# Splitting the gate products of a top-4 expert layer into groups of two batches, and parting the transposes around them

## The chip, the cores and the metric

One Trainium2 chip, one of its cores. The time is the device time of one execution in microseconds (us); the figure for a kernel is the median of its timed executions. A trace of one further execution shows what each engine did: PE is TensorE (PEld its weight loads), DVE is VectorE, ACT is ScalarE, POOL is GpSimd, SP is SyncE, which issues most transfers.

## The reference

A post-norm decoder layer on x of shape 8 x 128 x 256 (batch, position, channel), in float32:

```
x = layernorm(x + attention(x))        # 16 heads of 16, each projection W x + b + 0.5 A B x
x = layernorm(x + long_conv(x, ctx))   # kv = v * ctx over all pairs (i, j) of 8 channels in each of 16 heads
                                       # y = causal convolution of kv along the positions + skip * kv
                                       # out_j = sum over i of y_ij * ctx_i
x = layernorm(x + experts(x))          # gate = x @ wg (8 experts); softmax over the top 4
                                       # out = sum over the top 4 of weight_e * (w2_e @ relu(w1_e @ x))
```

The value that the weights multiply in the last line is 1 + gs - gs of the softmax, so that the experts' weights are 1 up to rounding. The gate decides which experts count.

## The kernel before

Everything stays in SBUF. The kernel runs three stages one after another, and its five engines each have a program of their own, written out by hand; semaphores order them against each other. What stands in an engine's program runs in that order.

**The convolution** runs over heads of channels, twice 16: `k` = 0 to 15 for batches 0 to 3 (half 0), 16 to 31 for batches 4 to 7 (half 1). For each, POOL forms the products `kv` (`products`), PE multiplies them by two Toeplitz blocks (`convolve(k, slot)`, L1151, two float32 products of 512 and 256 columns, each in two passes), and DVE multiplies by the context (`query`, L779) and sums over i (`gather`, L788). Four PSUM banks take turns (`CONV_BUFS`), so `convolve(k)` waits for the query of k-4.

**The second norm.** The sums, channels by positions, are turned to rows by four 128 x 128 transposes for each pair of batches (`turn_mix(pair)`, L1232); DVE adds them to the residual (`x2_sum`, L884), and after statistics and norm `turn_x2(n)` (L1240) transposes the rows of half `n` back. ACT copies them out twice (`x2T` and a rounded `x2T_hi`, L377), and POOL forms the difference `x2T_lo` (`split_x2T`, L600), one instruction for each pair of batches; each adds one to the semaphore `x2T_split`.

**The experts** run over pairs of batches `p` = 0 to 3 and experts `e` = 0 to 7, count k = 8p + e. `hidden(p, e)` (L1286) is six products of 256 columns (two chunks of channels, three products for the high and low parts, L1282 to L1284); ACT applies the relu twice (L399), POOL forms the low part (`split_hidden`, L607); `expert(p, e)` (L1298) is six products again, and DVE adds them with the token's weight (`combine`, L966). `hidden` runs two experts ahead (`AHEAD`). `expert(k)` waits for the split k and for `combine` of k-4.

**The gate** of a half is `gate_rows(n)` (L1250): for each of four batches four products whose stationary operand is 128 x 128 of x2T and whose moving operand is only 16 or 8 columns wide, all into one bank. One signal, `gate_done`, follows the last. DVE then sums and shifts (`gate_order`, L914 to L918), POOL forms all differences (`gates_apart`, L615), DVE ranks (`gate_rank`, `gate_soft`, `gate_weight`, L925 to L956). In POOL's program `gates_apart(0)` stands ahead of `split_hidden(0)`; `gates_apart(1)`, six small instructions of a root and an offset (L466 to L625) and then `split_hidden` of k = 16 follow each other. In DVE's program `gate_order(1)` stands behind `combine(1, 5)` and ahead of `combine(1, 6)`; the rest of the second gate, `combine(1, 7)`, `combine(2, 0)` and statistics (L661 to L671) follow. ACT waits for these statistics with `log_variance` (L299) ahead of the relu of k = 21, for which `hidden(2, 7)` waits.

Of the kernel before, what the change touches and what calls it, by code (L numbers as in the profile page):

```python
# [22 lines left out]
S = 128  # L23
D = 256
C = D // 128
# [7 lines left out]
NH = 16  # L33
CH = S // NH
E, TOP, HID = 8, 4, 128
# [5 lines left out]
HB = B // HALVES  # L41
CONV_BUFS = 4
# [9 lines left out]
AHEAD = 2  # L52
# [7 lines left out]
def program(nc, x, xT, ctx_rows, ctx_cols, WT, lora_mats, bqk, bvo, skip_bias, toep, ffnT, wgT, consts, out):  # L60
    with ExitStack() as stack:
        def sb(name, shape, dt=F32):
            return stack.enter_context(nc.sbuf_tensor(name, shape, dt))

        def sem(name):
            return stack.enter_context(nc.semaphore(name))
# [17 lines left out]
        wg_parts = sb("wg_parts", [128, C, 2, E], F32R)  # L84
# [45 lines left out]
        x2T_hi = sb("x2T_hi", [128, C, B * S], F32R)  # L130
        x2T_lo = sb("x2T_lo", [128, C, B * S], F32R)
# [23 lines left out]
        ps_gates = ps_expert[3], ps_turn[0]  # L155
# [32 lines left out]
        kv_ready, conv_done, z_ready, mixT_ready = sem("kv_ready"), sem("conv_done"), sem("z_ready"), sem("mixT_ready")  # L188
        mix_done, x2_summed, x2_ready = sem("mix_done"), sem("x2_summed"), sem("x2_ready")

        x2T_done, x2T_ready, gate_done, gating, gate_exp = (
            sem("x2T_done"), sem("x2T_ready"), sem("gate_done"),
            sem("gating"), sem("gate_exp"))
        gate_apart = sem("gate_apart")
        w_hi_ready, w_lo_ready, x2T_split, h_split, skip_ready = (
            sem("w_hi_ready"), sem("w_lo_ready"), sem("x2T_split"), sem("h_split"), sem("skip_ready"))
# [8 lines left out]
        def w1(t, c, e):  # L205
            return t[:, c * E * HID + e * HID:c * E * HID + (e + 1) * HID]

        def w2(t, e):
            return t[:, C * E * HID + e * D:C * E * HID + (e + 1) * D]
# [824 lines left out]
        def _(pe):  # L1034
            mm = nc.tensor.matmul
# [115 lines left out]
            def convolve(k, slot, first=False):  # L1151
                pe.wait_ge(ld_toep[slot], 4 * (k - slot) + 16)
                pe.wait_ge(kv_ready, k + 1)
                if not first:
                    pe.wait_ge(z_ready, k - CONV_BUFS + 1)
                near, far = toep_sb[:, slot, 0], toep_sb[:, slot, 1]
                chunk = lambda t, c: t.rearrange("p (b c n) -> p b c n", b=HB, c=C)[:, :, c]
                mm(ps_conv[slot][:], near, kv[:, slot], start=True, stop=False)  # L1158
                mm(chunk(ps_conv[slot][:], 1), far, chunk(kv[:, slot], 0), start=False, stop=True).then_inc(conv_done, 1)  # L1159
# [21 lines left out]
            for n in range(CHUNKS):  # L1181
                b, c = n // C, n % C
# [49 lines left out]
            def turn_mix(pair):  # L1232

                for b in (2 * pair, 2 * pair + 1):
                    for c in range(C):
                        at = (b % 2) * D + c * 128
                        last = turn_block(ps_turn[b // 2 % 2][:, at:at + 128], mixT[:, b, c], ident)
                last.then_inc(mix_done, 1)

            def turn_x2(n):  # L1240

                for b in range(HB * n, HB * n + HB):
                    pe.wait_ge(x2_ready, b + 1)
                    for c in range(C):
                        at = (b % 2) * D + c * 128
                        last = turn_block(ps_turn[b // 2 % 2][:, at:at + 128], x2[:, b, c * 128:(c + 1) * 128], ident)
                    if b % 2:
                        last.then_inc(x2T_done, 1)

            def gate_rows(n):  # L1250
                pe.wait_ge(wg_lo_ready, 1)
                pe.wait_ge(x2T_split, 2 * n + 2)
                for q in range(HB):
                    tokens = slice((HB * n + q) * S, (HB * n + q + 1) * S)
                    at = 2 * E * q
                    whole = lambda c, start, stop: mm(ps_gates[n][:, at:at + 2 * E], x2T_hi[:, c, tokens],
                                                      wg_parts[:, c].rearrange("p t e -> p (t e)"), start=start, stop=stop)
                    whole(0, True, False)
                    for c in range(C):
                        mm(ps_gates[n][:, at:at + E], x2T_lo[:, c, tokens], wg_parts[:, c, 0], start=False, stop=False)  # L1260
                    last = whole(1, False, True)
                last.then_inc(gate_done, 1)

            for u in range(CONV_BUFS):
                convolve(NH + u, u)
# [1 line left out]
            pe.wait_ge(vT_ready, B)  # L1267
            pe.wait_ge(direct_ready, B)
            turn_mix(0)
            turn_mix(1)  # L1270
            with pe.Fori(CONV_BUFS, NH - 7, CONV_BUFS) as i:
                for u in range(CONV_BUFS):
                    convolve(NH + i + u, u)
            for u in range(CONV_BUFS):
# [4 lines left out]
            def passes(out, hi, lo, rhs_hi, rhs_lo, start, stop):  # L1279


                mm(out, lo, rhs_hi, start=start, stop=False)  # L1282
                mm(out, hi, rhs_lo, start=False, stop=False)  # L1283
                return mm(out, hi, rhs_hi, start=False, stop=stop)  # L1284

            def hidden(p, e, first=False):  # L1286
                k = E * p + e
                if e == 0:
                    pe.wait_ge(x2T_split, p + 1)
                if not first:  # L1290
                    pe.wait_ge(h_ready, 2 * k - 2)
                for c in range(C):
                    at = lambda t: t[:, c, bass.ds(2 * S * p, 2 * S)]
                    last = passes(ps_hidden[e % 2][:, 0:2 * S], w1(ffn_hi, c, e), w1(ffn_lo, c, e), at(x2T_hi), at(x2T_lo),
                                  c == 0, c == C - 1)
                last.then_inc(h_done, 1)

            def expert(p, e, first=False):  # L1298
                k = E * p + e
                pe.wait_ge(h_split, k + 1)  # L1300
                if not first:
                    pe.wait_ge(combined, 2 * (k - EXPERT_BUFS) + 2)
                for u in range(2):
                    at = lambda t: t[:, e % HID_BUFS, u * S:(u + 1) * S]
                    last = passes(ps_expert[e % EXPERT_BUFS][:, u * D:(u + 1) * D], at(hT_hi), at(hT_lo), w2(ffn_hi, e),
                                  w2(ffn_lo, e), True, True)
                last.then_inc(expert_done, 1)

            pe.wait_ge(w_lo_ready, W_PARTS)
            hidden(0, 0, True)  # L1310
            hidden(0, 1, True)
            pe.wait_ge(z_ready, 2 * NH - CONV_BUFS + 1)
            gate_rows(0)
            pe.wait_ge(mixT_ready, 2 * NH)
            pe.wait_ge(x2T_ready, 4)
            turn_mix(B // 4)
            turn_mix(B // 4 + 1)
            pe.wait_ge(z_ready, 2 * NH)

            def hidden_and_expert(p, e, first=False, last=False):  # L1320
                if not last or e + AHEAD < E:
                    hidden(p + (e + AHEAD) // E, (e + AHEAD) % E)
                expert(p + e // E, e % E, first)

            for e in range(E + 2):
                if e == 3:
                    pe.wait_ge(gating, 1)
                hidden_and_expert(0, e, e < EXPERT_BUFS)
            for e in range(2, E + 2):
                hidden_and_expert(1, e)  # L1330
                if e == 2:
                    turn_x2(1)
                if e == 5:
                    gate_rows(1)
            for e in range(2, E + 2):
                hidden_and_expert(2, e)
            for e in range(2, WHOLE):
# [78 lines left out]
```

## Time and profile before

| | us |
|---|---|
| median of three timed executions | 194.96 |
| lowest, highest | 194.03, 195.65 |
| the profiled execution | 193.53 |
| its span, first to last instruction | 191.5 |
| PE busy in the span | 180.1 (94%) |
| DVE busy | 151.8 (79%) |
| POOL busy | 123.7 (65%) |
| ACT busy | 109.9 (57%) |

The profiled execution is one of its own and 1.43 us below the median; 2.03 us of it lie outside the span. Busy time of PE counts overlapping products, whose ends are modelled, so the distance from one product's start to the next one's is the better measure of what a product costs. A timeline row merges neighbours of one kind ("x2") and gives the idle time ahead of it, and what ended that, in brackets.

### The profile page before, as it was taken

Reading aid. Unit: us, or ns where it says so; the run is one execution under the profiler, and the core shown is the slowest. Engines: PE = TensorE matmul, PEld = TensorE weight load, DVE = VectorE, ACT = ScalarE, POOL = GpSimd, SP = SyncE. Lnnn points to the kernel's source line nnn. Section 1 sums busy time; section 2 is a strip of 40 time slices with the busy share of each in tenths; the row PEclk is TensorE's granted clock in tenths of the full one; section 3 lists DMA queues with packets and bytes.
Section 4 is the critical chain, followed back from the end, with each engine's and each line's share of the span. In section 5 each row is a group of like instructions: output and inputs, shape, how many; then the busy total and the mean of one; then the engine's idle time right before and its main releaser. Section 6 shows DMA issues by size and latency. Waiting matters only on the chain.

```text
span 191.5 us, 4282 instructions
## 1 busy us (share of the span) xinstructions
PE 180.1 (94%) x1298; PEld 137.9 (72%) x1298; DVE 151.8 (79%) x356; ACT 109.9 (57%) x443; POOL 123.7 (65%) x183
## 2 busy tenths in 40 slices
PE   7899999999999999899999999899999999999960
PEld 7656677777777777556666665457999999989950
DVE  0464758688888888995899999999799965997883
ACT  3269889998989897853242000045345782645530
POOL 2034353649494949698889999897545567647540
PEclk9999999999999999999999999999999999999997
DMA  4699910300000003211133332310000000101011
GB/s 120 182 312 375 380 55 5 124 15 5 0 2 3 0 5 108 113 32 56 53 86 96 95 109 84 110 55 0 0 3 0 0 7 0 56 3 43 12 55 55
DMA packets 10868, 13.47 MB, mean 70 GB/s; under 512 B 1536, under 2 KB 9856, under 8 KB 10464
## 3 DMA queue, kind: packets, MB, share of 16 engines
q1 hardware_dynamic: 10208, 12.99, 21.3%
q10 hardware_dynamic: 640, 0.23, 0.5%
q8 instruction: 10, 0.16, 0.3%
q14 instruction: 10, 0.08, 0.2%
HBM read 12.17 MB, written 1.05 MB: 69 GB/s over the span
## 4 chain that ended last, share of the span: by engine, by line
PE 65%; DVE 19%; issue 6%; ACT 4%; POOL 3%; DVEq 2%; ACTq 0%; POOLq 0%
PE bank L1094 8%; PE bank L1102 7%; PE bank L1067 7%; DVE z L779 6%; PE bank L1282 6%; PE bank L1284 5%; PE bank L1283 5%; PE bank L1158 5%; DVE vT L788 5%; PE bank L1116 4%; PE bank L1137 3%; PE bank L1078 3%; ACT probs L278 2%; PE bank L1159 2%; PE bank L1041 2%
## 5 line engine op out<-in xcount | busy, mean ns | idle before, releaser
L278 ACT ACTIVATE probs<-bank,bound 128x128 f32<-128x128 f32 x128 | 45.6, 384 | 6.7 <-DVE bound L722 6.1
L1158 PE MATMUL bank<-kv,toep_sb 128*128 128x512 f32 x64 | 33.1, 598 | 0.8 <-DVE z L779 0.8
L493 POOL TENSOR_TENSOR kv<-vT,ctx_c 128x512 f32<-128x512 f32 (+1 forms) x32 | 33.4, 1070 | 0.0
L607 POOL TENSOR_TENSOR hT_lo<-probs,hT_hi 128x256 fp32r<-128x256 f32 x32 | 23.9, 755 | 14.3 <-ACT hT_hi L399 7.6
L447 POOL TENSOR_TENSOR kM<-kT,const_sb 128x512 f32<-128x512 f32 x15 | 15.8, 1053 | 24.7 <-ACT kT L270 24.7
L722 DVE TENSOR_REDUCE bound<-bank 128x4 f32<-128x512 f32 x32 | 20.6, 685 | 13.7 <-PE bank L1094 13.7
L278 ACT ACTIVATION_READ_ACCUMULATOR probs<-bank,bound 128x1 f32 x128 | 28.6, 223 | 0.0
L966 DVE SCALAR_TENSOR_TENSOR x_sb<-bank,weight,x_sb 128x256 f32<-128x256 f32 x58 | 24.4, 477 | 4.4 <-PE bank L1284 4.3
L1159 PEld LDWEIGHTS bank<-kv,toep_sb 128*128 128x128 f32 x64 | 12.2, 190 | 15.3 <-issue 15.3
L399 ACT ACTIVATE probs<-bank 128x256 f32<-128x256 f32 x32 | 12.2, 381 | 18.1 <-PE bank L1284 18.0
L779 DVE TENSOR_TENSOR z<-bank,ctx_c 128x512 f32<-128x512 f32 x32 | 21.2, 682 | 1.3 <-PE bank L1159 0.3
L788 DVE TENSOR_REDUCE vT<-z 128x64 f32<-128x512 f32 x32 | 20.8, 673 | 0.0
L299 ACT ACTIVATE logs<-nw_h 128x1 f32<-128x1 f32 (+2 forms) x14 | 3.3, 234 | 30.1 <-DVE nw_h L671 30.1
L1102 PE MATMUL bank<-const_sb,probs 128*128 128x128 f32 x128 | 19.8, 277 | 0.7 <-ACT probs L278 0.7
L1094 PE MATMUL bank<-kM,qT 64*128 64x512 f32 x64 | 18.1, 640 | 1.4 <-ACT kT L270 0.8
L1159 PE MATMUL bank<-kv,toep_sb 128*128 128x256 f32 x64 | 19.0, 379 | 0.0
L1282 PE MATMUL bank<-x2T_hi,ffn_lo 128*128 128x256 f32 x64 | 18.5, 290 | 0.3 <-ACT hT_hi L399 0.3
L1282 PE MATMUL bank<-ffn_hi,hT_lo 128*128 128x256 f32 x64 | 18.6, 290 | 0.2 <-issue 0.2
L1284 PE MATMUL bank<-ffn_hi,hT_hi 128*128 128x256 f32 x64 | 17.9, 280 | 0.0
L1283 PE MATMUL bank<-x2T_lo,ffn_hi 128*128 128x256 f32 x64 | 17.9, 280 | 0.0
L1283 PE MATMUL bank<-ffn_lo,hT_hi 128*128 128x256 f32 x64 | 17.9, 279 | 0.0
L1284 PE MATMUL bank<-x2T_hi,ffn_hi 128*128 128x256 f32 x64 | 17.8, 278 | 0.0
(121 smaller groups left out, 416.6 us busy)
## 6 DMA issues: line engine op xcount, KB each, us to landing
toep_sb<-in_toep SPq DMA_DIRECT2D x32, 128.0 KB, 2.0
ffn_sb<-in_ffnT SPq DMA_DIRECT2D x2, 1024.0 KB, 9.2
xT_sb<-in_xT SPq DMA_DIRECT2D x8, 128.0 KB, 6.1
x_sb<-in_x SPq DMA_DIRECT2D x1, 1024.0 KB, 8.3
ctx_r<-in_ctx_rows SPq DMA_DIRECT2D x1, 1024.0 KB, 10.3
ctx_c<-in_ctx_cols SPq DMA_DIRECT2D x1, 1024.0 KB, 11.9
out<-x SPq DMA_DIRECT2D x7, 128.0 KB, 1.7
w_sb<-in_WT SPq DMA_DIRECT2D x2, 256.0 KB, 4.1
```

What stands on the lines that cost most here:

```text
L278: ins = nc.scalar.activation(probs[:, c, t, r * S:(r + 1) * S], ps_heads[c][t][:, r * S:(r + 1) * S], ACT.Exp, bias=bound[:, c, t, r:r + 1 ...
L493: nc.gpsimd.tensor_tensor(kv[:, slot].rearrange("p (m j i) -> p m j i", i=CH, j=CH), at(vT).unsqueeze(2).to_broadcast(shape), at(ctx_c).un ...
L779: nc.vector.tensor_tensor(z[:, par % 2].rearrange("p (m j i) -> p m j i", i=CH, j=CH), ps_conv[par][:].rearrange("p (m j i) -> p m j i", i ...
L788: nc.vector.tensor_reduce(mixT[:, half(n), :, bass.ds(CH * h, CH)].rearrange("p b c i -> p (b c) i"), z[:, par % 2].rearrange("p (m j i) - ...
L966: nc.vector.scalar_tensor_tensor(out=row(x2, 2 * p + u), in0=ps_expert[e % EXPERT_BUFS][:, u * D:(u + 1) * D], scalar=row(weight, 2 * p + ...
L1094: mm(ps_heads[c][t][:], qT[rows, b % 2, c], kM[rows, b % 2, c].rearrange("p w s -> p (w s)"), start=True, stop=True).then_inc(scores_done, 1)
L1102: last = turn_block(ps_heads[c][t][:, r * S:(r + 1) * S], probs[:, c, t, r * S:(r + 1) * S], ident)
L1158: mm(ps_conv[slot][:], near, kv[:, slot], start=True, stop=False)
L1159: mm(chunk(ps_conv[slot][:], 1), far, chunk(kv[:, slot], 0), start=False, stop=True).then_inc(conv_done, 1)
L1282: mm(out, lo, rhs_hi, start=start, stop=False)
L1283: mm(out, hi, rhs_lo, start=False, stop=False)
L1284: return mm(out, hi, rhs_hi, start=False, stop=stop)
```

## The change

Three edits, all in PE's program; no other engine's program changes, and PE issues the same products into the same banks.

1. `gate_rows(n)` becomes `gate_rows(n, q)`, the four products of one batch. It waits for that pair's part of `x2T_split` only; the last batch gives `gate_done`. In half 0 the order hidden(0,0), hidden(0,1), gate 0 to 3 becomes hidden(0,0), gate 0 and 1, hidden(0,1), gate 2 and 3. In half 1 gate 0 to 3 behind expert(1,5) becomes gate 0 and 1 behind expert(1,5), hidden(2,0), gate 2 and 3, expert(1,6).
2. `turn_mix(0)`, `turn_mix(1)` are parted by the `convolve` block of k = 20; one round of a hardware loop is written out for it.
3. `turn_mix(2)`, `turn_mix(3)` are parted by hidden(0,2), which stood behind both.

```diff
-            def gate_rows(n):
+            def gate_rows(n, q):
+
                 pe.wait_ge(wg_lo_ready, 1)
-                pe.wait_ge(x2T_split, 2 * n + 2)
-                for q in range(HB):
-                    tokens = slice((HB * n + q) * S, (HB * n + q + 1) * S)
...
-                last.then_inc(gate_done, 1)
+                pe.wait_ge(x2T_split, 2 * n + q // 2 + 1)
+                tokens = slice((HB * n + q) * S, (HB * n + q + 1) * S)
...
+                if q == HB - 1:
+                    last.then_inc(gate_done, 1)
...
             turn_mix(0)
+            convolve(NH + CONV_BUFS, 0)
             turn_mix(1)
-            with pe.Fori(CONV_BUFS, NH - 7, CONV_BUFS) as i:
+            for u in range(1, CONV_BUFS):
+                convolve(NH + CONV_BUFS + u, u)
+            with pe.Fori(2 * CONV_BUFS, NH - 7, CONV_BUFS) as i:
                 for u in range(CONV_BUFS):
                     convolve(NH + i + u, u)
...
             hidden(0, 0, True)
+            pe.wait_ge(z_ready, 2 * NH - CONV_BUFS + 1)
+            gate_rows(0, 0)
+            gate_rows(0, 1)
             hidden(0, 1, True)
-            pe.wait_ge(z_ready, 2 * NH - CONV_BUFS + 1)
-            gate_rows(0)
+            gate_rows(0, 2)
+            gate_rows(0, 3)
             pe.wait_ge(mixT_ready, 2 * NH)
             pe.wait_ge(x2T_ready, 4)
             turn_mix(B // 4)
+            hidden(0, AHEAD)
             turn_mix(B // 4 + 1)
             pe.wait_ge(z_ready, 2 * NH)
+            expert(0, 0, True)
...
-            for e in range(E + 2):
+            for e in range(1, E + 2):
...
             for e in range(2, E + 2):
-                hidden_and_expert(1, e)
+                hidden(1 + (e + AHEAD) // E, (e + AHEAD) % E)
+                if e == 6:
+                    gate_rows(1, 2)
+                    gate_rows(1, 3)
+                expert(1 + e // E, e % E)
                 if e == 2:
                     turn_x2(1)
                 if e == 5:
-                    gate_rows(1)
+                    gate_rows(1, 0)
+                    gate_rows(1, 1)
```

## Rows read from the trace of the kernel before

**Rows 1.** The page's slices: granted clock of TensorE, tenths, 40 equal slices.

```profile
PEclk9999999999999999999999999999999999999997
```

**Rows 2.** Windows: stretch, its length, busy us (instructions) by engine, PEclk, DMA.

```profile
133.78:136.34 2.56, 2.56 (x27) 2.56 (x25) 1.54 (x5) 0.81 (x3) 0.37 (x1) 1.00 0.00 0
137.30:150.70 13.40, 13.36 (x114) 13.36 (x114) 12.70 (x42) 8.12 (x25) 6.70 (x9) 1.00 0.01 1
```

**Rows 3.** Chain that ended last, 108 to 186 us: start, us, what.

```profile
135.67 0.24 DVE gate L914
135.97 0.61 POOL apart L615
136.59 0.71 POOL hT_lo L607
137.34 0.39 PE bank L1282
...
161.73 0.88 DVE x_sb L966 x2
...
170.04 0.38 ACT hT_hi L399
170.47 0.39 PE bank L1282
```

**Rows 4.** Timeline of PE, the first transposes: start, us, line, operation [idle].

```profile
113.85 1.04 PE L1237 MATMUL bank<-const_sb,vT 128*128 128x128 f32 x8
114.72 1.02 PE L1158 MATMUL bank<-kv,toep_sb 128*128 128x512 f32 x2
...
116.02 1.02 PE L1158 MATMUL bank<-kv,toep_sb 128*128 128x512 f32 x2
```

**Rows 5.** Timeline of PE, first gate and what follows it.

```profile
133.78 0.17 PE L1256 MATMUL bank<-wg_parts,x2T_hi 128*128 128x16 f32 x1
133.81 0.36 PE L1260 MATMUL bank<-wg_parts,x2T_lo 128*128 128x8 f32 x2
...
135.49 1.09 PE L1237 MATMUL bank<-const_sb,vT 128*128 128x128 f32 x8
136.34 0.36 PE L1282 MATMUL bank<-x2T_hi,ffn_lo 128*128 128x256 f32 x1
136.54 0.28 PE L1283 MATMUL bank<-x2T_lo,ffn_hi 128*128 128x256 f32 x1
...
143.05 0.28 PE L1282 MATMUL bank<-ffn_hi,hT_lo 128*128 128x256 f32 x1
```

**Rows 6.** Timeline of PE, second gate and the experts behind it.

```profile
157.59 0.28 PE L1284 MATMUL bank<-ffn_hi,hT_hi 128*128 128x256 f32 x1
158.25 0.25 PE L1256 MATMUL bank<-wg_parts,x2T_hi 128*128 128x16 f32 x1 [0.38 <-POOL x2T_lo L600]
...
159.91 0.26 PE L1256 MATMUL bank<-wg_parts,x2T_hi 128*128 128x16 f32 x1
...
163.62 0.35 PE L1282 MATMUL bank<-ffn_hi,hT_lo 128*128 128x256 f32 x1
...
169.88 0.28 PE L1284 MATMUL bank<-ffn_hi,hT_hi 128*128 128x256 f32 x1
```

**Rows 7.** Timeline of DVE around the three edits.

```profile
116.52 1.40 DVE L884 TENSOR_TENSOR x_sb<-bank,x 128x256 f32<-128x256 f32 x4
...
136.56 1.40 DVE L884 TENSOR_TENSOR x_sb<-bank,x 128x256 f32<-128x256 f32 x4
...
141.61 0.86 DVE L966 SCALAR_TENSOR_TENSOR x_sb<-bank,weight,x_sb 128x256 f32<-128x256 f32 x2
...
160.68 0.48 DVE L918 TENSOR_TENSOR soft<-gate,top 128x32 f32<-128x32 f32 x1
```

**Rows 8.** Timeline of POOL around the second gate.

```profile
156.80 1.30 POOL L600 TENSOR_TENSOR x2T_lo<-kM,x2T_hi 128x512 fp32r<-128x512 f32 x1
...
162.60 0.94 POOL L607 TENSOR_TENSOR hT_lo<-probs,hT_hi 128x256 fp32r<-128x256 f32 x1
```

## What the change will do, predicted

> **What bounds the kernel now.** I read the page's slices first, then the chain of waits, then PE's timeline at the three places that the diff touches, and at each what DVE and POOL wait for. PE is busy from end to end, and its granted clock stands at the upper of its two levels, 2.4 GHz, in every slice until the last [rows 1]; so no part of this execution can be won back from the clock. In the experts PE has no gaps to speak of: 13.36 us busy of 13.40 [rows 2]. There an order of products can only win where PE stands still. The chain [rows 3] shows where that is: at 137.34 (expert(0,0) behind DVE's gate, POOL's differences and POOL's first split) and at 170.47 (hidden(2,7) behind ACT's relu, which waits for DVE's statistics, whose queue starts with the combine at 161.73). One gap is not on the chain but is in PE's timeline: 0.38 us at 158.25, where the second gate waits for POOL's second x2T_lo [rows 6].
>
> **The prices.** A product of 256 columns starts 0.117 us after the one before: four and a half experts of twelve products each take 163.62 to 169.88, 53 steps of 0.118, a few hundredths lost at the first [rows 6]. A gate product costs about as much although it has 16 or 8 columns: from 133.81 to 135.49 there are fifteen, 0.112 us each. Eight transposes take 135.49 to 136.34, 0.108 each [rows 5]. What a switch costs shows at both ends of the narrow run: the first gate product is followed after 0.03 us (133.78 to 133.81), so entering gains 0.08, and the first wide product behind the transposes lasts 0.20 (136.34 to 136.54), so leaving costs 0.08 [rows 5]. Sixteen gate products are 0.03 + 15 x 0.112 = 1.71 us in one run, and 2 x (0.03 + 7 x 0.112) + 0.08 = 1.71 in two parted by a hidden. I take a switch as free; the bound is that the gain at entry fails, 0.08 to 0.12 for each of four new runs.
>
> **Edit 2, the first transposes.** The same 1.29 us block (114.72 to 116.02) now stands between two runs of four transposes [rows 4]. The block of k = 20 starts 0.43 us earlier, the blocks behind it start when they did. `turn_mix(1)` ends one block later, near 116.2 instead of 114.9 us (113.85 + 1.04). DVE wants it for the third of four sums that begin at 116.52, 0.35 each, so at 117.2 [rows 7]: 1.0 us to spare. Transfers of Toeplitz blocks are released by the block of k = 20 only, 0.43 us sooner. Cost nothing; without that slack it would be at most one block, 1.29.
>
> **Edits 1 and 3 in half 0.** Before: hidden(0,0), hidden(0,1), gate, transposes, hidden(0,2), then expert(0,0) waits 0.2 us. The gate's last product is at the same place, 135.4 us, since as many products stand ahead of it. So `gate_done`, DVE's sum (135.67), POOL's differences (135.97) and its first split (136.59) keep their times, and expert(0,0) its start at 137.34 [rows 3]. hidden(0,2) moves from 136.34 to about 135.92 and the last four transposes from 135.92 to 136.7; they end near 137.25, and DVE's third sum, due at 136.56 + 0.66 = 137.22, may wait up to 0.1 us [rows 7]. Behind it stands the ranking and the first combine at 141.61, done at 142.47; expert(0,4), which waits for it, starts at 143.05 [rows 5]: 0.58 us of slack swallow that. The relu of hidden(0,1) comes 0.8 us later; its split is POOL's second, behind the one that starts at 136.59. Sum of the half: 0, bounds -0.1 to +0.12 (one unpaid switch ahead of `gate_done`).
>
> **Edit 1 in half 1.** Now the terms.
> (a) expert(1,5) frees PE at 157.59 + 0.12 = 157.71. Gate 0 and 1 need only the first x2T_lo, long there; 0.81 us to 158.52. hidden(2,0) takes 0.20 + 5 x 0.117 = 0.79 to 159.31. Gate 2 and 3 need the second x2T_lo, which ends at 158.10 [rows 8]; 0.81 to 160.12. The gap of 0.38 [rows 6] is gone. expert(1,6) ends at 160.91; before it ended at 160.02 + 0.79 + 0.71 = 161.52. PE is 0.6 us ahead.
> (b) `gate_done` is not earlier: its last product starts at 160.01 instead of 159.91 [rows 6], +0.10, because hidden(2,0) stands ahead of it.
> (c) POOL's queue hangs on (b): differences, six small instructions, then the split of k = 16 from 162.60 to 163.54 [rows 8], all 0.10 later. expert(2,0) started at 163.62 [rows 6], directly behind that split, and will start near 163.70. PE gets there at 163.0, so its 0.6 us are spent waiting at a new place: this is what is late next, and behind it on PE stand all later products. From there the pace is that of before: 163.62 to 169.88 + 0.12 = 170.00 is 6.38 us, so hidden(2,7) is reached at 170.08.
> (d) DVE gains. combine(1,6) started at 161.73 [rows 3], when expert(1,6) was done. Now that product is done by 161.1, and DVE is free after its gate work, 160.68 + 0.48 + 0.10 = 161.26 [rows 7]. So DVE's queue moves 0.47 us forward, with nothing in it that waits for PE; the second relu that hidden(2,7) waits for moves from 170.04 to 169.57, and with it its end, from 170.43 to 169.95 [rows 3].
> (e) hidden(2,7) starts at the later of 170.08 and 169.95, against 170.47: 0.39 us won, and 0.1 more because a product after a standstill lasts 0.39 us instead of 0.28 [rows 3, 6] and this one doesn't stand. Sum 0.5 us, bounds 0.1 (two unpaid switches and a slower split: 0.94 us here, 0.71 at 136.59 [rows 3, 8]) to 0.7. Behind it PE sets the pace to the end, so it stays.
>
> **A rule that speaks for more.** The stretch from 133.78 to 136.34 has 24 narrow products and transposes and no wide one, and the granted clock is 1.00 in it [rows 2]. The Trainium skill, TensorE: Matmul & The Clock Gate, Part 4 (PE-mode transpose), says that transposes do not count as work for the clock gate, and its Part 1 that the gate drops the array to half rate when the engine looks idle. By that rule parting them could protect the clock, and this trace doesn't show that it needs protection; the sum by the rule is that of rival C below, by the row it is the 0.5 us.
>
> **Forecast.** The profiled execution would take 193.53 - 0.5 = 193.0 us. The timed runs lie higher, by 1.43 at the median, and I keep that offset: 194.96 - 0.5 = 194.5 us, 0.25% faster, which a measurement of this kernel can't tell from no change (about 1%, 1.95 us). Its own range is 194.2 to 194.9 by the terms, and half a microsecond more on each side for the scatter of the medians. Chance 0.55.
>
> **Rivals.**
> A. The gain doesn't arrive: DVE's queue doesn't start earlier, or another wait holds the statistics. For it: PE's 0.6 us are lost again by (c), and 0.47 hang on one place in DVE's order. Against it: in that queue no row after 161.73 waits for PE. Time 195.0 (193.5 profiled). Chance 0.13.
> B. Slower, through one mechanism: a late second `gate_done`. DVE's `gate_order(1)` stands ahead of combine(1,6) and POOL's differences ahead of all later splits, so lateness there is paid in full. It decides from 0.47 us on, where (d) is eaten up; by (b) and the bound for switches it is 0.10 + 3 x 0.12 = 0.46, and expert(2,0) would be as late. With the same switch unpaid in half 0 (0.12) hidden(2,7) comes up to 0.3 later than now: 195.3. For it: these gate products are priced from long runs only. Against: the ends of the run in [rows 5] gain and lose the same 0.08. Chance 0.12.
> C. Faster by the clock. The timed executions are 1.43 us longer than the profiled one and differ by 1.62; if that is PE work at 1.2 GHz around the narrow runs, which costs as much again as at 2.4, parting the runs saves up to 1.43 on top: 194.96 - 0.5 - 1.43 = 193.0. For it: the offset is unexplained. Against: a clock of 1.00 throughout the profiled execution [rows 1, 2], and an offset may lie outside the span. Chance 0.14.
> The rest, 0.06, is for what I don't see, with either sign, a fall of the clock in PE's new wait before expert(2,0) among it.
>
> **How the numbers follow.** Forecast and A and B lie within 1% of 194.96. C ends at 1.0%, so two thirds of its chance count as faster by over 1%, 0.09, and 0.02 of the rest: 0.11. Slower by over 1% has only the rest, 0.04, and scatter, 0.01: 0.05. Within 1%: 0.84. The range goes from C's 193.0 to B's 195.3 with 0.4 of scatter, 195.7.
>
> **What would show it.** Right: expert(1,6) follows the gate without a gap near 160.1; a new idle time of 0.6 to 0.7 us ahead of expert(2,0), ended by POOL's split; expert(0,0) still released at 137.3; combine(1,6) near 161.3; no or little idle at hidden(2,7), near 170.1; a span near 191.0. Wrong: gate sums on DVE later than 160.5 us in half 1, combine(1,6) still near 161.7, transposes that hold up DVE's third sum by more than 0.2 us, or a granted clock below 1.00 anywhere before 188 us.

## The result, and the profile after

The change made the kernel slower. Of 20 executions each, the kernel before takes 195.0 us at the median (193.31 to 195.67) and the changed one 196.09 (194.53 to 196.59): a ratio of 1.0052, with a 95% interval from 1.0026 to 1.0077. The profiled execution went from 193.53 to 194.53 us, its span from 191.5 to 192.7. Executions of one and the same kernel differ by some 1.5 us through their first ten microseconds, and some of the kernel before by 0.7 us more through the granted clock (both in the last section). Therefore the places below are counted from the sum of the first gate on DVE, which stands behind that start: 135.67 us before [rows 3], 135.53 after. In both traces the granted clock is 1.00 from there to 188 us.

| us behind the first gate's sum | before | after | after - before |
|---|---|---|---|
| ties, the ranking's first instruction on DVE | 2.21 | 2.32 | 0.11 |
| first combine | 5.94 | 7.19 | 1.25 |
| ACT starts the second half's norm | 12.49 | 14.21 | 1.72 |
| start of PE's last product | 49.39 | 50.75 | 1.36 |

So 1.72 us are lost in the first half of the batches and 0.36 are won back in the second. The chain of waits of the kernel after, from the first gate on (start, us, what), answers to [rows 3]:

```profile
135.53 0.24 DVE gate L914
...
137.94 0.88 DVE ties L925
...
139.75 0.72 DVE chosen L938
...
142.80 0.45 DVE x_sb L966 x2
...
148.98 0.74 DVE offset L987
...
152.41 0.39 PE bank L1286
...
164.72 0.73 POOL hT_lo L607
165.50 0.39 PE bank L1286
```

Before, the chain left DVE with the gate's sum, went through one split on POOL and stayed on PE from 137.34 on. After, it stays on DVE for 14 us, through the whole ranking and the combines to the offsets of the second norm. PE shows the same as new idle time, in brackets, in its timeline (start, us, line, operation):

```profile
143.73 0.36 PE L1286 MATMUL bank<-ffn_hi,hT_lo 128*128 128x256 f32 x1 [0.60 <-DVE x_sb L966]
...
152.41 0.39 PE L1286 MATMUL bank<-x2T_hi,ffn_lo 128*128 128x256 f32 x1 [0.73 <-ACT hT_hi L399]
...
159.30 0.17 PE L1256 MATMUL bank<-wg_parts,x2T_hi 128*128 128x16 f32 x1
...
165.50 0.39 PE L1286 MATMUL bank<-ffn_hi,hT_lo 128*128 128x256 f32 x1 [0.72 <-POOL hT_lo L607]
```

expert(0,4) waits 0.60 us for the first combine, the first hidden behind the second norm 0.73 us for ACT. The 0.38 us ahead of the second gate [rows 6] are gone (159.30 has no bracket), and expert(2,0) waits 0.72 at 165.50.

What holds DVE up is seen when DVE's ranking is laid beside POOL's splits. The instructions are called by the tile that they write (ties, above, rank, chosen, soft, weight; soft is written by L940 and again by L951). Before, DVE:

```profile
137.88 0.41 DVE L925 SCALAR_TENSOR_TENSOR ties<-apart,const_sb 128x256 f32<-128x256 f32 x1
138.32 0.85 DVE L929 SCALAR_TENSOR_TENSOR above<-apart,ties 128x256 f32<-128x256 f32 x1
...
139.66 0.18 DVE L938 TENSOR_SCALAR chosen<-rank 128x32 f32<-128x32 f32 x1
139.76 0.18 DVE L940 SCALAR_TENSOR_TENSOR soft<-rank,soft 128x32 f32<-128x32 f32 x1
...
140.60 0.17 DVE L951 TENSOR_TENSOR soft<-soft,total 128x32 f32<-128x32 f32 x1
```

and POOL, its third and fourth split:

```profile
138.06 0.83 POOL L607 TENSOR_TENSOR hT_lo<-probs,hT_hi 128x256 fp32r<-128x256 f32 x1
...
139.79 0.76 POOL L607 TENSOR_TENSOR hT_lo<-probs,hT_hi 128x256 fp32r<-128x256 f32 x1 [0.90 <-PE bank L1284]
```

After, DVE:

```profile
137.85 0.95 DVE L925 SCALAR_TENSOR_TENSOR ties<-apart,const_sb 128x256 f32<-128x256 f32 x1
138.84 0.42 DVE L929 SCALAR_TENSOR_TENSOR above<-apart,ties 128x256 f32<-128x256 f32 x1
...
139.75 0.72 DVE L938 TENSOR_SCALAR chosen<-rank 128x32 f32<-128x32 f32 x1
...
141.24 0.65 DVE L951 TENSOR_TENSOR soft<-soft,total 128x32 f32<-128x32 f32 x1
```

and POOL, its third, fourth and fifth split:

```profile
137.79 0.74 POOL L607 TENSOR_TENSOR hT_lo<-probs,hT_hi 128x256 fp32r<-128x256 f32 x1
...
139.71 0.74 POOL L607 TENSOR_TENSOR hT_lo<-probs,hT_hi 128x256 fp32r<-128x256 f32 x1 [1.18 <-PE bank L1288]
141.11 0.74 POOL L607 TENSOR_TENSOR hT_lo<-probs,hT_hi 128x256 fp32r<-128x256 f32 x1 [0.66 <-PE bank L1288]
```

Three instructions after start just behind a split, and none of them ends before that split does: ties starts 0.06 us behind the third split and ends at 138.80, 0.27 behind the split's end; chosen, short by itself, starts 0.04 behind the fourth, lasts 0.72 and ends 0.02 behind it; soft (L951) starts 0.13 behind the fifth and ends 0.04 behind it. Before, ties started 0.18 us ahead of the third split, only `above` met it (0.85), and chosen and soft (L940) slipped in ahead of the fourth, soft by 0.03 us. The sum of the differences, 0.11 later + 0.54 (ties) - 0.43 (above) + 0.54 (chosen) + 0.48 (soft, L951), is 1.24: the 1.25 of the table.

### The profile page after: what moved, and what is told of

Read it like the earlier page. It is cut to its first block, busy times and chain, and to the rows that moved or that the text cites. A ratio compares the mean times of both kernels' runs of the same rounds, so it can differ in the third digit from the quotient of the medians.

```text
span 192.7 us, 4276 instructions
## 1 busy us (share of the span) xinstructions
PE 179.5 (93%) x1298; PEld 137.3 (71%) x1298; DVE 153.4 (80%) x356; ACT 110.3 (57%) x443; POOL 123.6 (64%) x183
## 4 chain that ended last, share of the span: by engine, by line
PE 60%; DVE 22%; issue 6%; ACT 4%; DMA 2%; DVEq 2%; POOL 1%; SPq 1%; ACTq 0%; POOLq 0%
PE bank L1094 8%; PE bank L1102 7%; PE bank L1067 7%; DVE z L779 6%; PE bank L1286 5%; PE bank L1158 5%; DVE vT L788 5%; PE bank L1288 5%; PE bank L1287 5%; PE bank L1116 4%; PE bank L1137 3%; PE bank L1078 3%; ACT probs L278 2%; DMA xT_sb<-in_xT 2%; PE bank L1159 2%
## 5 line engine op out<-in xcount | busy, mean ns | idle before, releaser
L607 POOL TENSOR_TENSOR hT_lo<-probs,hT_hi 128x256 fp32r<-128x256 f32 x32 | 23.3, 736 | 15.8 <-ACT hT_hi L399 7.9
```

## The experiments

Theory 1: edit 3 is at fault. hidden(0,2) comes 0.4 us earlier and with it POOL's third split; the transposes behind it come later, and with them DVE's third sum. So DVE loses a race for something that the two engines can't use at once. Its rival, theory 2: the parted products or transposes cost something by themselves. Theory 3, of the lateness: DVE is late by the time it waits, with no race in it. All ratios are to the kernel before on the same chip.

### Edit 1 in half 1 alone

The kernel after with edit 2, edit 3 and half 0 of edit 1 undone; of half 0:

```diff
-            gate_rows(0, 0)
-            gate_rows(0, 1)
             hidden(0, 1, True)
-            gate_rows(0, 2)
-            gate_rows(0, 3)
+            for q in range(HB):
+                gate_rows(0, q)
```

> The kernel before with edit 1 in half 1 alone (gate 0 and 1 behind expert(1,5), gate 2 and 3 behind hidden(2,0)); the first half and the first transposes stay as before. Theory 1 (the loss is made in half 0 by edit 3, half 1 wins what the prediction gave it): 0.3 to 0.6 us faster than before; the gap of 0.38 us ahead of the second gate gone, a new one of 0.6 to 0.7 ahead of expert(2,0), the first combine near 141.6. Theory 2 (the parted gate products or the move of hidden(2,0) cost): 0.3 us or more slower.

Measured: 194.57 us against 194.83, ratio 0.9981 (0.9946 to 1.0016). The first combine comes 5.93 us behind the gate's sum (before 5.94), PE's last product 49.09 (before 49.39): 0.30 us won in the trace. The interval of the times holds 1, so the trace carries this. Its PE and POOL show where the rest of the 0.6 us stays:

```profile
165.52 0.39 PE L1283 MATMUL bank<-ffn_hi,hT_lo 128*128 128x256 f32 x1 [0.73 <-POOL hT_lo L607]
```

```profile
163.60 0.44 POOL L472 TENSOR_TENSOR rstd<-rstd,nw_a 128x2 f32<-128x2 f32 x1
164.13 0.38 POOL L623 TENSOR_TENSOR final_offset<-moments,rstd 128x2 f32<-128x2 f32 x1
```

The wait ahead of expert(2,0) is there as foretold, and two of the six small POOL instructions ahead of the split take 0.44 and 0.38 us instead of 0.20: DVE's ranking of the second gate now runs beside them (ties from 163.58, above from 164.03).

### Edits 1 and 2 without edit 3

```diff
             turn_mix(B // 4)
-            hidden(0, AHEAD)
             turn_mix(B // 4 + 1)
+            hidden(0, AHEAD)
```

> The kernel after with edit 3 undone: hidden(0,2) stands behind all transposes again, gates parted in both halves, first transposes parted. Theory 1 (edit 3 lets POOL's third split start before DVE's ranking, which then waits behind it): the loss of the kernel after is gone, 0.3 to 0.6 us faster than before, third split again from about 138.0, ties 0.41 us long, first combine near 141.6. Theory 2 (the parted gate of half 0 or the parted first transposes cost): 0.5 to 1.2 us slower than before, as the kernel after.

Measured: 194.75 us against 194.83, ratio 0.9978 (0.9942 to 1.0013); first combine at 5.93, last product at 49.10. The same as edit 1 in half 1 alone, so edit 2 and the parted gate of half 0 cost nothing, and with edit 3 the whole loss goes. Theory 2 falls.

### Edit 3 alone

```diff
             turn_mix(B // 4)
+            hidden(0, AHEAD)
             turn_mix(B // 4 + 1)
             pe.wait_ge(z_ready, 2 * NH)
+            expert(0, 0, True)
...
-            for e in range(E + 2):
+            for e in range(1, E + 2):
```

> The kernel before with edit 3 alone: hidden(0,2) between the transposes of the last two pairs, expert(0,0) behind them. Theory 1: slower than before by 1.2 to 1.7 us, more than the kernel after, since nothing of half 1 is won: third split from 137.8, ties near 0.9 us long, first combine near 142.8, offsets of the second norm 1.3 to 1.6 us later. Theory 2: within 0.3 us of before.

Measured: 196.9 us against 194.83, ratio 1.0105 (1.0051 to 1.0159). First combine at 7.20, norm at 14.22, last product at 51.16, 1.77 us later than before. Its ranking has the rows of the kernel after:

```profile
139.51 0.96 DVE L925 SCALAR_TENSOR_TENSOR ties<-apart,const_sb 128x256 f32<-128x256 f32 x1
...
141.41 0.72 DVE L938 TENSOR_SCALAR chosen<-rank 128x32 f32<-128x32 f32 x1
```

Edit 3 alone makes the whole loss. Taken with the 0.30 us that edit 1 wins, +1.77 - 0.30 = 1.47 us, against 1.36 in the kernel after.

### The ranking 0.14 us later, nothing else

```diff
             x2_sum(3)
+            nc.vector.memset(idle[:], 0.0)
             gate_rank(0)
```

> The kernel before with one instruction added on DVE ahead of the ranking of the first gate: zeros into a tile of 128 x 128 that nothing reads, some 0.1 to 0.2 us. Theory 1 (a race between DVE's ties and POOL's third split, decided within 0.2 us; the loser waits until the other is done): the added instruction costs more than its own time: ties or the instruction behind it wait for the third split, the first combine comes 0.5 to 1.2 us later, the kernel is 0.5 to 1.5 us slower. Theory 3 (DVE is late only through the transposes that it waits for, no race): slower by the instruction's own time at most, 0 to 0.2 us.

Measured: 196.02 us against 194.83, ratio 1.0102 (1.0053 to 1.0151). First combine at 7.13, norm at 14.15, last product at 51.82. The added instruction lasts 0.17 us and puts ties 0.14 us later, and at the second norm that has become 1.66 us, more than ten times as much. DVE, then POOL:

```profile
137.76 0.17 DVE L975 MEMSET idle<- 128x128 f32 x1
137.85 0.35 DVE L926 SCALAR_TENSOR_TENSOR ties<-apart,const_sb 128x256 f32<-128x256 f32 x1
...
139.57 0.18 DVE L939 TENSOR_SCALAR chosen<-rank 128x32 f32<-128x32 f32 x1
139.66 0.73 DVE L941 SCALAR_TENSOR_TENSOR soft<-rank,soft 128x32 f32<-128x32 f32 x1
```

```profile
139.62 0.74 POOL L608 TENSOR_TENSOR hT_lo<-probs,hT_hi 128x256 fp32r<-128x256 f32 x1 [0.82 <-PE bank L1286]
```

Theory 3 falls. But the place is another than expected: ties still gets in ahead of the third split, and it is soft (L941) that comes 0.04 us behind the fourth split's start, where before it came 0.03 ahead, and a later one meets the fifth. The order of the kernel before has a margin of 0.03 us here.

The last product is 2.43 us late, 0.77 more than the norm, and that part goes with the clock. The second gate stands undivided in this kernel, and behind it the granted clock falls to its lower level, 1.2 GHz: it is 0.50 from 161.95 to 164.72 us. From the norm to the last product it takes 37.67 us, against 36.90 before and 36.94 with edit 3 alone, which has the same second gate and no such fall in its trace. The page's slices of the clock, then PE, the gate's first product and two products behind the gate, 0.22 us apart instead of 0.12:

```profile
PEclk9999999999999999999999999999999996999998
```

```profile
159.74 0.25 PE L1258 MATMUL bank<-wg_parts,x2T_hi 128*128 128x16 f32 x1 [0.37 <-POOL x2T_lo L601]
...
162.16 0.41 PE L1286 MATMUL bank<-x2T_hi,ffn_hi 128*128 128x256 f32 x1
162.38 0.41 PE L1284 MATMUL bank<-x2T_hi,ffn_lo 128*128 128x256 f32 x1
```

### The kernel after, third split held until ties are done

```diff
             for e in range(E):
+                if e == 2:
+                    pool.wait_ge(gating, 4)
                 split_hidden(e, e, e < HID_BUFS)
```

> The kernel after with one wait added on POOL: its third split (k = 2) starts when DVE's ties are done. Theory 1a (the early third split alone makes the loss): ties back to 0.41 us, first combine within 0.2 us of the kernel before's place, the kernel 0.8 to 1.4 us faster than the kernel after. Theory 1b (the later transposes alone suffice: DVE comes 0.1 us late and then meets the fourth and fifth split): ties 0.41 us, but later instructions of the ranking still of 0.6 to 0.8 us, the kernel within 0.5 us of the kernel after.

Measured: 194.84 us, ratio 1.0007 (0.9969 to 1.0044) where the kernel after has 1.0052. First combine at 5.80, last product at 49.05. DVE, then POOL:

```profile
139.50 0.42 DVE L927 SCALAR_TENSOR_TENSOR ties<-apart,const_sb 128x256 f32<-128x256 f32 x1
139.95 0.43 DVE L931 SCALAR_TENSOR_TENSOR above<-apart,ties 128x256 f32<-128x256 f32 x1
```

```profile
139.99 0.98 POOL L607 TENSOR_TENSOR hT_lo<-probs,hT_hi 128x256 fp32r<-128x256 f32 x1 [0.51 <-DVE ties L927]
```

One wait on POOL takes the loss away, with DVE's 0.11 us of lateness left in (ties at 2.33). So without the early split edit 3 costs nothing here. The race can be lost by POOL too: its split starts 0.04 us behind `above` and lasts 0.98 us instead of 0.74.

### Third split held until rank is done

```diff
-                    pool.wait_ge(gating, 4)
+                    pool.wait_ge(gating, 6)
```

> The kernel after with the third split held until DVE's rank is done. Under theory 1 (DVE and POOL exclude each other, some instructions of DVE against the splits) ties and the next instruction take 0.41 and 0.42 us, which neither the kernel before nor the kernel after has for both; the third split runs from about 139.2 to 140.0 and still comes ahead of expert(0,2); first combine 0.3 to 1.0 us earlier than in the kernel after; time 0.3 to 1.2 us below the kernel after. Against it (no exclusion, the long instructions are long by themselves): ties or the instruction behind it stay at 0.8 to 0.95 us, and holding the split only delays expert(0,2): slower than the kernel after by 0.3 us or more.

Measured: 195.97 us, ratio 1.0061 (1.0025 to 1.0097): no gain in time over the kernel after, where one was expected. The first combine is 0.45 us earlier (6.74 against 7.19) and the last product 0.49 (50.26 against 50.75); the intervals of the times don't tell 0.5 us apart. ties and above take 0.42 and 0.43 us, but later instructions lose instead:

```profile
141.00 0.73 DVE L942 SCALAR_TENSOR_TENSOR soft<-rank,soft 128x32 f32<-128x32 f32 x1
...
142.83 0.75 DVE L958 TENSOR_TENSOR weight<-weight,chosen 128x32 f32<-128x32 f32 x1
```

### Third split held until the weights are done

```diff
-                    pool.wait_ge(gating, 4)
+                    pool.wait_ge(gating, 13)
```

> The kernel after with the third split held until the weights of the first gate are done. A look at the ranking with no split of POOL beside it: under theory 1 each of its instructions takes its short time (ties 0.41, above 0.42, chosen, soft and weight 0.17 to 0.19), ties to weights 2.7 to 2.9 us instead of 4.5; expert(0,2) waits for its split from about 140.2 to 141.5. Without exclusion some of the instructions stay at 0.6 to 0.95 us. The time is not the question; 0 to 1.5 us around the kernel after.

The ranking without any split beside it:

```profile
137.72 0.42 DVE L927 SCALAR_TENSOR_TENSOR ties<-apart,const_sb 128x256 f32<-128x256 f32 x1
138.17 0.43 DVE L931 SCALAR_TENSOR_TENSOR above<-apart,ties 128x256 f32<-128x256 f32 x1
...
139.08 0.18 DVE L940 TENSOR_SCALAR chosen<-rank 128x32 f32<-128x32 f32 x1
...
140.03 0.17 DVE L953 TENSOR_TENSOR soft<-soft,total 128x32 f32<-128x32 f32 x1
...
140.46 0.19 DVE L958 TENSOR_TENSOR weight<-weight,chosen 128x32 f32<-128x32 f32 x1
```

Every instruction takes its short time, and from the start of ties to the end of the weights it is 2.93 us; in the kernel before it is 3.35 (137.88 to 141.23), after 4.49 (137.85 to 142.34). The price is on PE: expert(0,2) waits 1.31 us for the held split, and one execution took 194.66 us, with the last product at 50.64. So every long instruction of this ranking is one that ran beside a split, and holding all splits back isn't worth it.

### Without edit 3, third split held until rank is done

Edits 1 and 2 without edit 3, and on POOL:

```diff
             for e in range(E):
+                if e == 2:
+                    pool.wait_ge(gating, 6)
```

> The kernel after without edit 3 and with the third split held until rank is done: a version that could beat both kernels. Theory 1: ties and above 0.41 and 0.42 us, first combine up to 0.4 us earlier than in the kernel before unless the fourth split now meets soft; 0.3 to 0.9 us faster than the kernel before. If the held split meets chosen or soft instead: within 0.3 us of the kernel after without edit 3 (0.2% faster than before), or slower.

Measured: 194.16 us, ratio 0.9978 (0.9944 to 1.0013), the same as without the hold (0.9978); last product at 49.10 in both. above is short, 0.43 us, but soft now meets the held split and takes 0.74: first combine at 6.09. And an earlier DVE doesn't help by itself: ACT's logarithm for the norm stands behind a relu that PE paces, and the norm starts at 12.58 with the first combine at 6.09, at 12.56 with it at 5.93, and at 12.56 with it at 5.80 (the run that holds the third split for ties).

### Half 1 alone, POOL's split of k = 16 ahead of the root

```diff
-                split_hidden(k, k % E)
+                if k != 2 * E:
+                    split_hidden(k, k % E)
                 if k == E + 7:
                     gates_apart(1)
+                    split_hidden(2 * E, 0)
```

> Edit 1 in half 1 alone, and on POOL the split of k = 16 moved ahead of the six small instructions of the root and the offset that stood between the second gate's differences and it. If expert(2,0) waits for nothing but that queue (0.73 us in the run with edit 1 in half 1 alone): the wait is gone, hidden(2,7) is reached just behind the relu of k = 21, and the kernel is 0.4 to 0.7 us faster than with edit 1 in half 1 alone, 0.7 to 1.1 us (0.4 to 0.6%) faster than before. If the later offset holds up ACT's norm and the relus behind it, or the shifted splits now meet DVE's ranking: within 0.3 us of the run with edit 1 in half 1 alone, or slower.

Measured: 194.16 us against 194.39, ratio 0.9963 (0.9923 to 1.0003); last product at 48.70, 0.69 us earlier than before and 0.39 earlier than with edit 1 in half 1 alone. POOL, then PE:

```profile
162.75 0.74 POOL L607 TENSOR_TENSOR hT_lo<-probs,hT_hi 128x256 fp32r<-128x256 f32 x1
```

```profile
164.59 0.28 PE L1285 MATMUL bank<-ffn_hi,hT_lo 128*128 128x256 f32 x1
```

expert(2,0) starts without a gap at 164.59; counted from the first gate's sum that is 0.87 us earlier than in the other run. Less than half of that is left at the end, since ACT's norm now waits for the later offset and holds up the relu of k = 18. It is the fastest version tried, at the lower edge of what was expected, and its interval just reaches 1.

## Why the prediction was wrong

**The step that failed is the sum of half 0**, put at 0 with bounds of -0.1 and +0.12; it measured 1.72 us at the second norm. Two things in it were wrong. It followed hidden(0,1), whose relu comes later, into POOL's queue, but not hidden(0,2), which comes 0.4 us earlier: its relu and thus POOL's third split came earlier too, 2.26 us behind the gate's sum instead of 2.39. An earlier product was booked as free; here it gave POOL the turn that DVE had had. And the wait of DVE's third sum was foreseen at up to 0.1 us (0.11 measured) and paid out of 0.58 us of slack, as if a delay stayed as long as it is. It is the starting point of a race: 0.14 us and nothing else became 1.66 us at the second norm in the run with one added instruction. The prediction's own sign of being wrong, a third sum held up by more than 0.2 us, was never reached.

**What the profile would have told.** `above` stood in the trace of before with 0.85 us beside ties with 0.41 for the same shape, and chosen (L938), 0.18 us in the first gate, took 0.48 in the second:

```profile
164.97 0.48 DVE L938 TENSOR_SCALAR chosen<-rank 128x32 f32<-128x32 f32 x1
```

No row names a wait there: it lies inside the instruction's busy time. The Trainium skill, GPSIMD Engine Reference, 1. Specifications, says that GpSimd shares its SBUF interfaces with VectorE, and that they contend where a DVE instruction reads two inputs from SBUF or runs in a 2-port mode. The traces agree: ties, above, soft and weight, with two inputs in SBUF, take 0.41 to 0.43 and 0.17 to 0.19 us alone and up to 0.96 beside a split, while the combines, which read PSUM and SBUF, keep 0.48 throughout. chosen, with one input, is held up too (0.18 and 0.72); in which mode it runs, no trace here shows.

**The rest of the steps.** The prices held: a gate product after a wide one is followed after 0.03 us and the first wide one behind the run takes 0.20, at the new switches too. Edit 2 cost nothing. Half 1 went as worked out, counted from the end of expert(1,5), which is 1.59 us later than before: the gate's sum at 161.90 is 0.10 late as in (b), combine(1,6) at 162.78 is 0.54 early (0.47 in (d)), expert(2,0) waits 0.72 us (0.7 in (c)), hidden(2,7) has no wait (e). The sum was 0.30 us alone and 0.36 in the kernel after, against 0.5, within its bounds: the term that was too small is POOL's queue in (c), where two small instructions took twice their time and expert(2,0) started 0.2 us later than foreseen. One price was misread without weight: eight transposes from 135.49 to 136.34 are 0.106 us each, not 0.108.

**The rivals.** B foretold a slower kernel, but by a late second gate; that gate was 0.10 us late as forecast, so the sign came true through another mechanism. A didn't happen. C's 1.43 us are not made around the narrow products but, as far as the traces show, in the first ten microseconds (last section), and both profiled executions, before [rows 1] and after, have the upper level in every window to 188 us. But its mechanism exists in a smaller form that the prediction had no term for: 24 of the 69 executions of the kernel before that ran beside the experiments have a mean granted clock of 0.981 or 0.982, the others 0.993 to 0.996, and they are about 0.7 us longer, about as much as the 0.77 us of the run with one added instruction. Of 91 executions of the eight kernels with a parted second gate none is below 0.989. So parting the second gate seems to be worth a further 0.7 us in about a third of the executions; the counts say it, but no trace of the kernel before with such a fall was kept.

**What stays open.** Whether the later transposes of edit 3 would cost without the early split when POOL's queue is as in the kernel before: the added instruction says yes, the held split says no, and they differ by which instruction meets which split. That was not tried further.

## What to carry to other kernels

Where VectorE and GpSimd both work between the same products, an order by hand is also an order of their meetings: an instruction moved forward on one engine can start a piece of GpSimd work that holds up a VectorE instruction until it ends (here up to 0.96 us for 0.42). Look for instructions of one shape with two durations before trusting a slack, and lay the two engines' rows side by side. A gain on PE is worth only as much as the queue that it meets next: here 0.6 us became 0.3, and moving one instruction on POOL brought it to 0.7.

## What the runs showed of the hardware

The 1.4 us between the median and the profiled execution, which rival C put down to narrow products, are as large as a difference that is made in the first ten microseconds. The kernel before in its profiled execution, and the run with edit 1 in half 1 alone, PE's first products:

```profile
3.90 1.69 PE L1049 MATMUL bank<-kv 16*128 16x256 f32 x16
5.52 0.94 PE L1041 MATMUL bank<-warm 128*128 128x128 f32 x6
...
9.50 1.13 PE L1094 MATMUL bank<-kM,qT 64*128 64x512 f32 x4 [0.80 <-ACT kT L270]
```

```profile
3.90 2.09 PE L1049 MATMUL bank<-kv 16*128 16x256 f32 x16
5.92 1.65 PE L1041 MATMUL bank<-warm 128*128 128x128 f32 x6
...
10.97 1.13 PE L1094 MATMUL bank<-kM,qT 64*128 64x512 f32 x4 [0.77 <-ACT kT L270]
```

The same six products take 0.94 us in the one and 1.65 in the other, and the first scores start 1.47 us later; behind that the two keep the distance (1.54 us at the first gate). The granted clock reads 1.00 in these windows in both, so the record doesn't show why. Executions of every kernel with more than one fall into groups about that far apart, which is why differences of half a microsecond were read from the traces, behind this stretch.

The second difference is the clock behind the second gate. Executions of the kernel before have spans of 191.3 to 191.7 or 193.0 to 193.1 us, and with a mean clock of 0.981 or 0.982 of 192.1 to 192.3 or 193.5 to 193.9. Where the clock falls in these, no trace shows; the one trace with a fall is that of the run with one added instruction, where it comes behind a gap of 0.37 us and the sixteen gate products. Of the twelve executions of the two experiments that keep the second gate undivided (edit 3 alone, and the added instruction) nine have a mean clock of 0.988 or less. The first gate has no gap ahead of it; two experiments leave it undivided and part only the second, and none of their 24 executions has such a fall. Whether the gap or the unbroken run of narrow products brings the fall in the second gate was not tested: edit 1 takes both away at once.
